# Cross attention with queries and keys in two tables that also hold maxima and bias, and products on TensorE that nothing reads

## The chip, the cores and the metric

One Trainium2 core runs the whole network in one launch. It has five engines with a queue of their own each: TensorE (PE, whose weight loads the profile calls PEld), VectorE (DVE), ScalarE (ACT), GpSimd (POOL) and SyncE (SP, which only issues DMAs here). Semaphores order them; an engine executes its queue in order, so an instruction that waits holds up all behind it. The metric is the device time of one execution in microseconds (us).

## The reference

The input x is 4 batches of 512 rows of 128 numbers; the context is 4 batches of 77 rows. Eight stages add to x one after the other: attention over the context, a mixture of experts (SwiGLU), attention over the context, a convolutional MLP, a windowed attention with a gate, a local transformer of 6 layers, attention over the context, a mixture of experts (GELU). The change concerns the three attentions over the context, which are all of this form (16 heads of 8 numbers, tau and delta per batch):

```python
q = _split_heads(query @ Wq.T + bq)
k = _split_heads(key @ Wk.T + bk)
v = _split_heads(value @ Wv.T + bv)
scores = jnp.einsum('bhqd,bhkd->bhqk', q, k)
scores = scores * tau[:, :, None, None] + delta[:, None, None, :]
scores = scores / jnp.sqrt(jnp.asarray(DK, scores.dtype))
p_attn = jax.nn.softmax(scores, axis=-1)
x = jnp.einsum('bhqk,bhkd->bhqd', p_attn, v)
x = x.transpose(0, 2, 1, 3).reshape(query.shape[0], -1, H * DK)
return x @ Wo.T + bo

x = x + _L0_xcond_ref(_layernorm(x, axis=-1), ctx_1024, ctx_1024, condB_tau[:, None], fside_BxS2_0, ...)
x = x + _L0_ffn_ref(_layernorm(x, axis=-1), ...)
```

## The kernel before

`CrossAttention` runs three times: attention 0 from the start to about 146 us, attention 1 from 305 to 466 (beside it the preparation of the convolution, `ConvMlp`), attention 3 from 2289 to 2417; its keys and values are made inside the last layer of the transformer. Between them lie the experts (146 to 305 and 2417 to 2560), convolution and windowed attention (466 to 576) and the transformer (576 to 2289).

An attention handles 8 windows w (`NW`) of 256 queries, two windows per batch of x, in 16 rounds q = 2w + rd (`NQ`). The 16 heads lie as four groups j of 32 partitions, four heads i of 8 lanes in each. Keys are spread (`v_spread`) into `kz`, where head i of a group has only its own 8 lanes, so a product over 32 lanes gives one head's scores. Four products over four groups of 32 rows can run side by side.

A window needs its softmax maxima before its exponentials. So scores are made twice. First as queries by keys: `pe_score` (L505: a bf16 product with 3 rows that writes the bias delta; L510: an fp32 product of 308 columns, four heads of 77 keys, on top) and `v_max` (L673) takes the maximum of each head. `pe_turn_max` (L522) turns the maxima and ACT copies them to `mT` (`a_max`, L744). Then as keys by queries: `pe_less` (L537, L541), the product and on top of it one with `pick` that subtracts the maximum; ACT exponentiates (L711, with delta as the bias of each key). `pe_weigh` (L559, L562) forms the weighted values and the sums, `v_divide` (L681, L686) divides, `pe_project` (L576) applies Wo and DVE adds the result to x (L617).

The loop in `tensor` sets PE's order: in round q the scores of the window w + 1 (the window ahead), less of round q, in the second round (rd = 1) the project of window w − 1, then weigh of round q − 1 and, in the second round, the turned maxima of w + 1. In three second rounds (q = 1, 5, 9, `batch`) the rows of a further batch are turned (`turn_rows`, L276), copied by ACT (`a_cols`, L733), multiplied by Wq (`pe_queries`, L487) and copied with tau and bias (`a_queries`, L738). DVE's order is written in `vector`: the maxima of the window ahead, divisions, additions, and in between steps of the normalisation (`norm_steps`, L242 to L257) of the rows that come next, which `fill` takes from a list, one at a time or all at once.

Delta comes to every partition in a broadcast of 154 KB, and class `Delta` splits it on DVE into three bf16 parts (L370 to L384). In attention 1, POOL's queue has the convolution's first products (`p_early`, L1583, 3.8 us) ahead of the memset of the value frame (`p_start`, L762), on which ACT's copy of the values waits. In `Experts`, PE makes routing products (`pe_route`), counts (`pe_count`, L998 to L1004) and an index of rows (L960), then waits for the first gather of rows.

## Time and profile before

| | |
|---|---|
| median of 3 runs | 2580.67 us (2577.85 to 2581.8) |
| the profiled execution | 2578.68 us, span 2576.8 us |
| mean granted clock of TensorE | 0.935 of 2.4 GHz |
| PE busy | 2253.4 us, 87% |
| DVE busy | 1922.1 us, 75% |
| ACT, POOL busy | 48%, 45% |

The span is the time from the first to the last recorded instruction; the profiled execution's own time is 1.9 us longer. Busy times say how full an engine is over all stages. What a stage waits for is read from the chain of waits: it is followed back from the last instruction, from each piece to what released it. The granted clock is 1.00 where TensorE runs at 2.4 GHz and 0.50 where it runs at 1.2.

### The profile page before, as it was taken

How to read it: one execution, taken by the hardware profiler on the slowest of the kernel's cores; microseconds unless marked ns; L12 is line 12 of the kernel's file. 1: busy time of each engine (PE TensorE's matmuls, PEld its weight loads, DVE VectorE, ACT ScalarE, POOL GpSimd, SP SyncE). 2: the span in 40 equal slices, each digit the busy share in tenths (PEclk: the TensorE clock that was granted, in tenths of full speed). 3: DMA queues.
4: the chain of work that ended last, by engine and by line, in shares of the span. 5: the costliest groups of instructions: out<-in, count | busy, mean ns of one | idle time of the engine just before them, and what ended most of it. 6: DMA issues, size and time to landing. Idle time of an engine off the chain costs nothing.

```text
span 2576.8 us, 83647 instructions
## 1 busy us (share of the span) xinstructions
PE 2253.4 (87%) x36400; PEld 1557.1 (60%) x36496; DVE 1922.1 (75%) x4241; ACT 1237.9 (48%) x2267; POOL 1161.4 (45%) x854
## 2 busy tenths in 40 slices
PE   6859778966999999999999999999999999879674
PEld 3537644443666766666767666766666676645464
DVE  4553376667998988988898989898989889455612
ACT  2423233333556556565565655656565655333231
POOL 1025410004666656565556656665656565210064
PEclk9969888887999999999999999999999999787788
DMA  7101200000111111012111211121111110120012
GB/s 246 65 19 36 55 16 1 1 10 20 35 32 35 53 41 42 22 35 65 44 31 35 65 31 31 31 65 35 40 35 31 35 40 23 47 84 6 13 35 76
DMA packets 62105, 107.09 MB, mean 42 GB/s; under 512 B 11604, under 2 KB 46687, under 8 KB 55212
## 3 DMA queue, kind: packets, MB, share of 16 engines
q1 hardware_dynamic: 57004, 93.45, 12.8%
q0 software_dynamic: 4736, 8.29, 1.5%
q8 instruction: 289, 4.73, 0.8%
q14 instruction: 76, 0.62, 0.1%
HBM read 42.70 MB, written 13.24 MB: 22 GB/s over the span
## 4 chain that ended last, share of the span: by engine, by line
PE 63%; DVE 15%; issue 9%; POOL 9%; ACT 2%; DMA 2%; SPq 1%; POOLq 0%; DVEq 0%; ACTq 0%
PE ps L2013 9%; PE ps L2116 6%; PE ps L2095 5%; POOL mem L2730 4%; PE ps L2034 4%; PE ps L2022 4%; PE ps L2057 4%; PE ps L2072 3%; PE ps L2175 3%; PE ps L2161 2%; POOL mem L2743 2%; PE ps L2152 2%; PE ps L1039 2%; PE ps L559 2%; PE ps L537 2%
## 5 line engine op out<-in xcount | busy, mean ns | idle before, releaser
L2730 POOL TENSOR_TENSOR mem<-mem 128x512 f32<-128x512 f32 x384 | 572.9, 1500 | 577.2 <-DVE mem L2290 573.7
L2013 PE MATMUL ps<-mem 128*128 128x512 f32 x768 | 382.7, 611 | 4.4 <-DVE mem L2290 2.0
L2569 ACT ACTIVATE mem<-ps 128x512 f32<-128x512 f32 x384 | 222.2, 604 | 155.4 <-PE ps L2034 154.8
L2548 ACT ACTIVATE mem<-ps 128x512 f32<-128x512 f32 x384 | 220.6, 598 | 124.7 <-PE ps L2013 85.0
L2285 DVE TENSOR_TENSOR mem<-ps,mem 128x512 f32<-128x512 f32 x384 | 258.4, 673 | 21.4 <-ACT mem L2548 21.2
L2290 DVE TENSOR_TENSOR mem<-ps,mem 128x512 f32<-128x512 f32 x384 | 260.8, 679 | 0.0
L2034 PEld LDWEIGHTS ps<-mem 128*128 128x128 f32 x1536 | 186.0, 143 | 109.5 <-issue 95.8
L2095 PEld LDWEIGHTS ps<-mem 64*64 64x64 f32 x12288 | 195.6, 136 | 82.7 <-issue 81.1
L2297 DVE TENSOR_REDUCE mem<-mem 128x16 f32<-128x1024 f32 x192 | 231.8, 1207 | 0.0
L2743 POOL TENSOR_TENSOR mem<-mem 128x1024 f32<-128x1024 f32 x96 | 182.3, 1899 | 95.9 <-DVE mem L2359 95.9
L2095 PE MATMUL ps<-mem 64*64 64x32 f32 x12288 | 208.3, 221 | 11.8 <-issue 9.5
L2034 PE MATMUL ps<-mem 128*128 128x128 f32 x1536 | 213.6, 276 | 2.3 <-POOL mem L2737 1.9
L2022 PE MATMUL ps<-mem 128*128 128x512 f32 x384 | 203.2, 611 | 9.7 <-ACT mem L2558 6.9
L2013 PEld LDWEIGHTS ps<-mem 128*128 128x128 f32 x768 | 132.0, 192 | 110.1 <-issue 90.9
L2737 POOL TENSOR_TENSOR mem<-mem 128x1024 f32<-128x1024 f32 x96 | 182.1, 1897 | 13.2 <-DVE mem L2332 13.2
L2116 PE MATMUL ps<-mem 128*128 128x128 f32 x1536 | 184.7, 280 | 2.4 <-ACT mem L2608 2.4
L2116 PEld LDWEIGHTS ps<-mem 128*128 128x128 f32 x1536 | 181.3, 197 | 8.3 <-issue 5.7
L2342 DVE TENSOR_REDUCE mem<-ps 128x8 f32<-128x512 f32 x192 | 131.1, 683 | 60.3 <-PE ps L2057 60.2
L711 ACT ACTIVATE mem<-ps,mem 77x512 f32<-77x512 f32 x192 | 115.5, 678 | 114.2 <-PE ps L541 114.2
L673 DVE TENSOR_REDUCE mem<-ps 128x8 f32<-128x616 f32 x96 | 76.3, 795 | 121.7 <-PE ps L510 121.7
L2057 PEld LDWEIGHTS ps<-mem 64*32 64x32 f32 x12288 | 128.6, 105 | 52.2 <-issue 52.2
L2057 PE MATMUL ps<-mem 64*32 64x64 f32 x12288 | 146.0, 226 | 9.6 <-issue 9.6
(294 smaller groups left out, 4160.3 us busy)
## 6 DMA issues: line engine op xcount, KB each, us to landing
mem<-mem SPq DMA_DIRECT2D x48, 768.0 KB, 5.8
mem<-in_Wqkv SPq DMA_DIRECT2D x6, 1536.0 KB, 6.5
mem<-mem SPq DMA_DIRECT2D x36, 256.0 KB, 3.5
y<-mem SPq DMA_DIRECT2D x8, 512.0 KB, 6.2
mem<-in_W12T SPq DMA_DIRECT2D x8, 512.0 KB, 7.5
mem<-y SPq DMA_DIRECT2D x16, 256.0 KB, 4.9
mem<-in_L3W SPq DMA_DIRECT2D x16, 256.0 KB, 5.5
mem<-in_L2Wo SPq DMA_DIRECT2D x6, 512.0 KB, 7.0
```

The costliest lines, as they stand in the source:

```text
L2013: e.matmul(self.K.ps[:, o, :], self.columns(u, bb), self.K.l2[l % 2]["Wqkv"][:, 512 * i:512 * i + 512], start=True, stop=True, skip_group_ ...
L2022: e.matmul(self.K.ps[:, k, :], self.columns(u, bb), self.K.l2[l % 2]["Wqkv"][:, 2048 + 512 * j:2560 + 512 * j], start=True, stop=True, ski ...
L2034: last = e.transpose(ps[:, o, 128 * c:128 * c + 128], self.T1[r % 2][k][:, h:h + 128], self.K.ident)
L2057: last = e.matmul(ps[row:row + 32, banks[odd], at:at + 64], self.qT[ur][64 * hp:64 * hp + 64, bb, c, 32 * wn:32 * wn + 32], self.kT[ur][64 ...
L2095: last = e.matmul(ps[64 * hp:64 * hp + 64, banks[wi], at:at + 32], src[keys, bb, 128 * c + 64 * hp:128 * c + 64 * hp + 64], self.PT[keys, ...
L2116: last = e.matmul(ps[:, k, 128 * bb:128 * bb + 128], self.oT[:, c, bb, :], self.K.l2[l % 2]["Wo"][:, c, :], start=c == 0, stop=c == 7, ski ...
L2285: e.tensor_tensor(h3(t1)[:, hh], src, bc(self.CT[:, t4, k, :], 1, 8), ALU.mult)
L2290: e.tensor_tensor(view(self.T2[:, 512 * j:512 * j + 512], "p (h a c) -> p h a c", h=8, a=2), swapped, bc(view(self.SN[:, t4, k, :], "p (a ...
L2297: e.tensor_reduce(self.ss[bb][:, H * k:H * k + H], h3(self.SQ), AX.X, ALU.add).then_inc(s("square_sums"), 1)
L2569: e.activation(to, view(self.K.ps[:, self.FEATURE[i], :], "p (c q) -> p c q", c=4), ACT.Copy).then_inc(s("placed"), 1)
L2730: e.tensor_tensor(t1[:, cols], t1[:, cols], self.T2[:, cols], ALU.add).then_inc(s("rotated"), 1)
L2743: e.tensor_tensor(p, p, bc(self.sms[g % 2], 2, 64), ALU.mult).then_inc(self.s("soft"), 1)
```

## The change

Wq and Wk become 128 by 256: two tables. The first holds heads 0 to 2 of each group on lanes 0 to 23, the second head 3 on lanes 0 to 7. Lanes 24 to 27 are for the four maxima: there the keys have −1 (as bias of Wk), the queries 0, to which DVE adds the turned maxima (`v_less`, a DVE addition of 128 by 2 by 256 in place, from PSUM). Lane 28 is the bias: the queries have 1, and the keys get delta by a product of one row (`bias_rows` by `delta`). So bias and maximum come with the scores themselves: `pe_score` has no bf16 products and takes 231 and 77 columns, `pe_less` has 8 products in place of 16, the exponentials have no bias, and the copy `a_max`, `pick`, `deltaT`, `dl3` and class `Delta` go. There are two key products and two query products, each with its copy, and `v_spread` has eight steps in place of four.

Products whose result nothing reads are added: 8 bf16 products of 32 by 256 after every less (`pe_beside`), and groups of 128 by 256 (`idle`): 100 in attention 1 ahead of the first turn, 14 ahead of the last project of each attention, 36, 56 and 88 in both mixtures of experts, 80 and 20 at the start of the transformer. POOL's `p_early` moves behind the first bias rows. Some addresses move.

```diff
+    def load_bias(self, e, sem):
+        e.dma_start(self.bias_rows[0:1], self.d["bias_rows"]).then_inc(sem, 16)
+        e.dma_start(self.delta[0:1], self.d["delta"].rearrange("(o b) l -> o (b l)", o=1)).then_inc(sem, 16)
...
+    def idle(self, e, k, n):
+        z = self.ident.bitcast(BF16)
+        for _ in range(n):
+            e.matmul(self.ps[:, k, 0:256], z[:, 0:128], z, start=True, stop=True, skip_group_check=True)
...
-class Delta:
...
-        e.wait_ge(K.s[self.name], 16)
-        v(e.tensor_scalar(dl1, dlf, SCALE8, None, ALU.mult))
-        for j in range(3):
-            e.wait_ge(v.sem, v.n)
-            v(e.tensor_copy(dlh[:, j], dl1))
...
-        e.wait_ge(*self.constants)
-        e.wait_ge(*s.at("keys", 1))
+        e.wait_ge(*s.at("keys", 2))
+        if self.arrive:
+            K.idle(e, 2, 100)
         self.pe_turn_rows(e, 0)
-        self.pe_queries(e, 0)
+        self.pe_queries(e, 0, 0)
+        self.pe_queries(e, 0, 1)
...
             if batch:
-                self.pe_queries(e, q // 4 + 1)
+                self.pe_queries(e, q // 4 + 1, 0)
             if q < self.NQ:
                 self.pe_less(e, q)
+                self.pe_beside(e)
+            if batch:
+                self.pe_queries(e, q // 4 + 1, 1)
             if ahead:
                 self.pe_score(e, w + 1, 2 * rd + 1)
+            if rd == 1 and w == self.NW:
+                K.idle(e, 0, 14)
             if rd == 1 and 1 <= w <= self.NW:
                 self.pe_project(e, w - 1)
...
+        e.wait_ge(*self.constants)
+        self.pe_keys(e, 0)
...
+        e.wait_ge(*s.at("keys", 1))
+        self.pe_keys(e, 1)
+    def pe_keys(self, e, n):
+        K, o = self.K, self.K.ps[:, 7, 0:B * L]
+        e.matmul(o, self.w["Wk"][:, 128 * n:128 * n + 128], view(K.ctxT, "p b l -> p (b l)"), start=True, stop=False,
+                 skip_group_check=True)
+        e.matmul(o, K.bias_rows[0:1], K.delta[0:1], start=False, stop=True, skip_group_check=True).then_inc(self.s("keys_mm"), 1)
...
+        if n:
+            e.wait_ge(*s.at("queries", 2 * b + 1))
+        e.matmul(K.ps[:, 7, :], self.w["Wq"][:, 128 * n:128 * n + 128], K.chunk(b), start=True, stop=True,
...
-        for x in range(2):
-            j = 2 * (k % 2) + x
-            p = slice(32 * j, 32 * j + 3)
-            e.matmul(K.ps[:, first + x, 0:4 * L], K.ones3[p, 0:128], view(K.dl3[p, b], "p h l -> p (h l)"), start=True,
-                     stop=False, skip_group_check=True)
-        for x in range(2):
-            j = 2 * (k % 2) + x
-            p = slice(32 * j, 32 * j + 32)
-            last = e.matmul(K.ps[:, first + x, 0:4 * L], self.qT[p, b % 2, 128 * t:128 * t + 128],
-                            view(self.kz[p, b], "p h l -> p (h l)"), start=False, stop=True, skip_group_check=True)
+        for n, heads in enumerate((slice(0, 3), slice(3, 4))):
+            cols = slice(L * heads.start, L * heads.stop)
+            for x in range(2):
+                j = 2 * (k % 2) + x
+                p = slice(32 * j, 32 * j + 32)
+                last = e.matmul(K.ps[:, first + x, cols], self.qT[p, n, b % 2, 128 * t:128 * t + 128],
+                                view(self.kz[p, b, heads], "p h l -> p (h l)"), start=True, stop=True, skip_group_check=True)
...
-                e.matmul(K.ps[0:L, 2 + j, 256 * x:256 * x + 256], self.kz[p, b, i, :], self.qT[p, b % 2, cols], start=True,
-                         stop=False, skip_group_check=True)
-            for j in range(4):
-                p = slice(32 * j, 32 * j + 32)
-                last = e.matmul(K.ps[0:L, 2 + j, 256 * x:256 * x + 256], K.pick[p, i, :], self.mT[w % 2][p, :], start=False,
-                                stop=True, skip_group_check=True)
+                last = e.matmul(K.ps[0:L, 2 + j, 256 * x:256 * x + 256], self.kz[p, b, i, :], self.qT[p, i // 3, b % 2, cols],
+                                start=True, stop=True, skip_group_check=True)
...
+    def pe_beside(self, e):
+        z = self.K.ident.bitcast(BF16)
+        for _ in range(8):
+            e.matmul(self.K.ps[96:128, 2, 0:256], z[:, 0:32], z, start=True, stop=True, skip_group_check=True)
...
+            if rd == 0 and w < self.NW:
+                self.v_less(e, w)
...
+            e.tensor_tensor(self.kz[:, b, 0:3], bc(self.kTs[:, 0, b * L:b * L + L], 1, 3), bc(heads[:, 0:3], 2, L),
+                            ALU.mult).then_inc(self.s("keys_spread"), 1)
...
+    def v_less(self, e, w):
+        s, q = self.s, self.qT[:, :, w // 2 % 2, 256 * (w % 2):256 * (w % 2) + 256]
+        e.wait_ge(*s.at("max_turn", w + 1))
+        e.tensor_tensor(q, q, bc(self.K.ps[:, 7, 0:256], 1, 2), ALU.add).then_inc(s("max_cols"), 1)
...
+        self.a_queries(e, 0, 0)
+        self.a_queries(e, 0, 1)
         if self.early:
             after(e, self.before)
-        self.a_max(e, 0)
...
+                if batch and j == 2:
+                    self.a_queries(e, q // 4 + 1, 1)
...
-                             bias=self.deltaB[0:L, w // 2:w // 2 + 1]).then_inc(s("exped"), 1)
-            if rd == 1 and ahead:
-                self.a_max(e, w + 1)
...
-            if self.beside:
-                self.beside.p_early(e)
...
+            if b == 0 and self.beside:
+                self.beside.p_early(e)
...
             self.pe_route(e, b)
             if b == B - 2:
                 self.pe_turn(e, b + 1)
+        K.idle(e, 4, 36)
         e.wait_ge(K.s["constants"], 1)
         e.wait_ge(*s.at("one_hot", 1))
         self.pe_count(e)
+        K.idle(e, 4, 56)
...
         last.then_inc(s("index"), 1)
+        K.idle(e, 4, 88)
         e.wait_ge(*self.weights_loaded)
         self.pe_in(e, 0)
...
+        K.idle(e, 6, 80)
         for bb in range(2):
             self.pe_turn_x(e, 0, bb)
...
             self.pe_values(e, 0, n)
+        K.idle(e, 4, 20)
...
-        self.attention.delta.sync(e)
-        e.dma_start(K.deltaT[0:L], K.d["deltaT"]).then_inc(K.s["again"], 16)
-        e.dma_start(K.pick, K.d["pick"]).then_inc(K.s["again"], 16)
+        K.load_bias(e, K.s["again"])
...
+def by_sets(w, most):
+    out = np.zeros((w.shape[0], 2, 4, 32), np.float32)
+    heads = w.reshape(-1, 4, 32)
+    out[:, 0, :, 0:24], out[:, 1, :, 0:8] = heads[:, :, 0:24], heads[:, :, 24:32]
+    out[..., 24:28] = most
+    return out.reshape(-1, 256)
```

How the order moves on PE, in round q = 1 of attention 0 (rd = 1, a batch round), from the turned rows to the scores that follow. Before (L505 and L510 scores, L487 queries, L537 and L541 less):

```order
L276 MATMUL ps<-mem 128x128 x4
L505 MATMUL ps<-mem 128x308 x2
L510 MATMUL ps<-mem 128x308 x2
L487 MATMUL ps<-mem 128x512
L537 MATMUL ps<-mem 77x256 x4
L541 MATMUL ps<-mem 77x256 x4
```

After (L286 turned rows, L496 scores, L476 queries, L523 less, L552 the products beside it):

```order
L286 MATMUL ps<-mem 128x128 x4
L496 MATMUL ps<-mem 128x231 x2
L496 MATMUL ps<-mem 128x77 x2
L476 MATMUL ps<-mem 128x512
L523 MATMUL ps<-mem 77x256 x8
L552 MATMUL ps<-mem 32x256 x8
L476 MATMUL ps<-mem 128x512
L496 MATMUL ps<-mem 128x231 x2
```

The second query product stands behind less and the products beside it, and ahead of the next scores; before, L537 and L541 came twice and the scores followed.

On DVE at the end of attention 0, between the last normalisation steps for the experts (L226, L229, L257) and casts of constants. Before:

```order
L226 SCALAR_TENSOR_TENSOR mem<-mem 128x4
L229 SCALAR_TENSOR_TENSOR mem<-mem 128x4
L257 TENSOR_SCALAR mem<-mem 128x128 x4
L2852 CAST mem<-mem 128x128
L2854 CAST mem<-mem 128x128
```

After (the same steps are L230, L233, L261; L673 is now `v_less`):

```order
L230 SCALAR_TENSOR_TENSOR mem<-mem 128x4
L233 SCALAR_TENSOR_TENSOR mem<-mem 128x4
L261 TENSOR_SCALAR mem<-mem 128x128 x4
L673 TENSOR_TENSOR mem<-mem,ps 128x2x256
L2851 CAST mem<-mem 128x128
```

The addition of the last window's maxima stands behind the whole normalisation; before, the copy of these maxima was in ACT's queue.

## Rows read from the trace of the kernel before

**Rows 1.** The page: chain by engine, and the group of a DVE addition.

```profile
PE 63%; DVE 15%; issue 9%; POOL 9%; ACT 2%; DMA 2%; SPq 1%; POOLq 0%; DVEq 0%; ACTq 0%
...
L2285 DVE TENSOR_TENSOR mem<-ps,mem 128x512 f32<-128x512 f32 x384 | 258.4, 673 | 21.4 <-ACT mem L2548 21.2
```

**Rows 2.** Chain of waits, two batch rounds: start us, us on the chain, what.

```profile
99.74 2.00 PE ps L487 x2
...
377.46 1.05 PE ps L487 x2
```

**Rows 3.** Busy time by stretch, fourteen half-clock stretches: five of them and the sum.

```profile
core 0: us, PE busy (x) PEld busy (x) DVE busy (x) ACT busy (x) POOL busy (x), PEclk, DMA share, GB/s
97.20:103.80 6.60, 6.57 (x32) 3.21 (x36) 0.80 (x1) 1.37 (x2) 1.09 (x1) 0.50 0.00 0
145.00:197.00 52.00, 23.52 (x119) 19.17 (x120) 24.61 (x113) 8.26 (x13) 17.42 (x15) 0.51 0.12 22
...
394.60:401.00 6.40, 6.40 (x56) 3.90 (x52) 3.48 (x14) 0.38 (x1) 0.00 (x0) 0.50 0.00 0
...
2322.80:2329.60 6.80, 6.80 (x62) 4.36 (x58) 1.45 (x4) 0.38 (x1) 1.09 (x1) 0.50 0.01 2
2350.00:2360.30 10.30, 10.30 (x88) 5.91 (x90) 4.07 (x16) 1.40 (x4) 0.00 (x0) 0.50 0.09 25
...
sum 243.40, PE 138.63 PEld 91.78 DVE 121.04 ACT 37.68 POOL 59.39; mean PE 9.90 PEld 6.56 DVE 8.65 ACT 2.69 POOL 4.24
```

**Rows 4.** Busy time by stretch: two pauses of PE, and what follows the first.

```profile
115.70:116.80 1.10, 0.07 (x2) 0.00 (x1) 1.07 (x4) 0.93 (x2) 0.00 (x0) 1.00 0.00 0
117.00:128.00 11.00, 10.94 (x158) 6.64 (x155) 6.51 (x14) 4.06 (x8) 0.00 (x0) 1.00 0.09 25
2347.60:2348.80 1.20, 0.04 (x2) 0.04 (x4) 1.10 (x4) 1.13 (x2) 0.00 (x0) 1.00 0.00 0
```

**Rows 5.** Chain of waits, from 104 to 128 in attention 0.

```profile
104.80 0.13 PE ps L505 x2
...
118.27 0.57 PE ps L559 x8
118.84 0.43 PE ps L562 x8
...
125.52 1.77 DVE mem L681
```

**Rows 6.** Chain of waits, start of attention 0.

```profile
9.90 3.95 DMA mem<-in_delta
...
19.14 1.37 PE ps L469 x2
...
29.30 0.79 ACT mem L738
```

**Rows 7.** Timeline, start of attention 1: start us, us, instruction, [idle before <-what ended it].

```profile
326.26 3.79 POOL L1583 TENSOR_TENSOR mem<-mem 128x512 f32<-128x512 f32 x3 [13.55 <-DMA mem<-in_cvb]
...
331.88 0.76 ACT L728 ACTIVATE mem<-ps 77x128 f32<-77x128 f32 x4 [24.14 <-POOL mem L762]
...
336.13 0.46 PE L505 MATMUL ps<-mem 3*128 3x308 bf16 x4 [0.87 <-ACT mem L738]
```

**Rows 8.** Timeline, end of attention 0.

```profile
132.24 0.38 ACT L744 ACTIVATE mem<-ps 128x256 f32<-128x256 f32 x1 [1.80 <-PE ps L522]
...
134.10 1.12 DVE L257 TENSOR_SCALAR mem<-mem 128x128 f32<-128x128 f32 x4
```

**Rows 9.** Timeline of PE, routing and first gather of the first experts.

```profile
152.11 3.42 PE L987 MATMUL ps<-mem 128*128 128x8 f32 x16
...
188.25 1.09 PE L1018 MATMUL ps<-mem 128*128 128x128 f32 x4 [10.97 <-DMA mem<-x,mem]
```

**Rows 10.** Timeline, start of the transformer.

```profile
578.51 1.00 POOL L2647 MEMSET mem<- 128x512 f32 x2
...
586.00 1.94 PE L276 MATMUL ps<-mem 128*128 128x128 f32 x8 [10.68 <-DVE mem L257]
...
615.18 5.77 PE L2034 MATMUL ps<-mem 128*128 128x128 f32 x32
```

More of the change, by code:

```diff
@@ L144, in __init__ @@
         self.ctxk = tile3(B, D)
-        self.pick = tile3(4, L)
-        self.deltaT = words(B)
-        self.dl3 = view(words(2 * 4 * L).bitcast(BF16), "p (a b c) -> p a b c", a=B, b=4)
+        self.bias_rows = words(128)
+        self.delta = words(B * L)
         self.xweights("0")
@@ L289, in __init__ @@
         self.K = K
-        self.delta = Delta(K, "delta", K.late)
         self.ends = [(K.s["first_cleared"], 4), (K.s["tau_scaled"], 1)]
@@ L398 @@
     NQ = 2 * NW
-    TOTALS = dict(keys_mm=1, values_mm=1, keys=1, values=4, query_bias=1, value_frame=2, keys_spread=B, rows=NT, row_bias=B,
-                  rows_turned=B, cols=B, queries_mm=B, queries=B, scored=4 * NW, maxed=4 * NW, max_turn=NW, max_cols=NW,
+    TOTALS = dict(keys_mm=2, values_mm=1, keys=2, values=4, query_bias=2, value_frame=2, keys_spread=2 * B, rows=NT, row_bias=B,
+                  rows_turned=B, cols=B, queries_mm=2 * B, queries=2 * B, scored=4 * NW, maxed=4 * NW, max_turn=NW, max_cols=NW,
                   lessened=4 * NQ, exped=4 * NQ, weighed=NQ, att=NW, projected=NW, added=NW)
@@ L413, in __init__ @@
         self.oz = tile3(4, 32)
-        self.bqs = words(B)
-        self.deltaB = words(B)
-        self.qT = tile3(2, S)
+        self.bqs = tile3(2, B)
+        self.qT = tile4(2, 2, S)
         self.mx = [tile3(2, 128) for _ in range(2)]
-        self.mT = [words(256) for _ in range(2)]
         self.rcp = words(256)
@@ L423, in __init__ @@
         self.pt = [tile4(4, 2, 256) for _ in range(3)]
-        assert pt_where or m.at <= K.late - 1024
-        self.delta = Delta(K, "delta3", m.at) if early else None
+        assert pt_where or m.at <= K.late
         self.constants = (K.s["again"], 32) if early else (K.s["first"], 128)
@@ L519, in pe_turn_max @@
         else:
-            e.wait_ge(*s.at("queries", w + 1))
+            e.wait_ge(*s.at("queries", 2 * w + 2))
         for t in range(2):
@@ L638, in v_start @@
         self.extra = iter(())
-        if self.delta:
-            self.delta.vector(e)
         e.wait_ge(K.s["xw" + self.n], 128)
         e.wait_ge(v.sem, v.n)
-        e.tensor_tensor(self.bqs, bc(self.w["bq"][:, 0], 1, B), K.tauB, ALU.mult).then_inc(s("query_bias"), 1)
+        for n in range(2):
+            e.tensor_scalar(self.bqs[:, n, :], K.tauB, self.w["bq"][:, n:n + 1], K.heads[:, 4:5], ALU.mult,
+                            ALU.add).then_inc(s("query_bias"), 1)
         v(e.memset(self.oz[0:L], 0.0))
@@ L718, in a_start @@
         e.wait_ge(K.s["xw" + self.n], 128)
-        e.wait_ge(*self.constants)
-        e.activation(self.deltaB[0:L], K.deltaT[0:L], ACT.Copy, scale=SCALE8)
-        e.wait_ge(*s.at("keys_mm", 1))
-        e.activation(self.kTs, ps[:, 7, 0:B * L], ACT.Identity, bias=self.w["bk"]).then_inc(s("keys"), 1)
+        self.a_keys(e, 0)
         e.wait_ge(*s.at("values_mm", 1))
@@ L728, in a_start, with a_keys @@
             e.activation(vz[0:L, :, :, i, 8 * i:8 * i + 8], pv[:, :, :, i, :], ACT.Copy).then_inc(s("values"), 1)
+        self.a_keys(e, 1)
+    def a_keys(self, e, n):
+        s = self.s
+        e.wait_ge(*s.at("keys_mm", n + 1))
+        e.activation(self.kTs[:, n], self.K.ps[:, 7, 0:B * L], ACT.Identity, bias=self.w["bk"][:, n:n + 1]).then_inc(s("keys"), 1)
     def a_cols(self, e, b):
@@ L1967, in tensor @@
         self.next.pe_start(e)
-        freed[7], freed[6] = [following.at("keys", 1)], [following.at("values", 4)]
+        freed[7], freed[6] = [following.at("keys", 2)], [following.at("values", 4)]
         for bb in range(2):
@@ L2903, in _ @@
                 stage.sync(e)
-            for name, count in (("first", 128), ("xw0", 128), ("delta", 16), ("later", 192), ("zero", 128), ("moe0", 256),
+            for name, count in (("first", 128), ("xw0", 128), ("later", 192), ("zero", 128), ("moe0", 256),
                                 ("xw1", 128), ("small", 128), ("l2_0", 144), ("l2_1", 144), ("l2f", 112 * DEPTH),
-                                ("kept", 16), ("back", 16), ("moe3", 288), ("xw3", 128), ("delta3", 16), ("again", 32),
+                                ("kept", 16), ("back", 16), ("moe3", 288), ("xw3", 128), ("again", 32),
                                 ("put0", 432), ("put1", 432), ("put2", 288), ("rows_stored", 128)):
@@ L2930, in constants @@
     start = hidden | (j < 32)
+    r = p % 32
+    heads = np.stack([(r // 8 == i) | (r == 24 + i) for i in range(3)] + [(r < 8) | (r == 27), r == 28], 1) | (r == 28)[:, None]
+    heads = heads.astype(np.float32)
     return dict(
```

97 lines of the change are left out of this document (33 added, 64 removed).

## Prediction

> **What bounds the kernel now.** TensorE (PE) makes up 63% of the chain that ended last, DVE 15% [rows 1]. So I read the chain of waits first, for what each stage waits on, and then the granted clock by stretch, because PE's time depends on it: a query product takes 2.00 us at the half clock and 1.05 at the full one [rows 2]. Fourteen stretches in or beside the stages that the change touches run at the half clock (1.2 GHz); they hold 138.63 us of PE work [rows 3]. At 2.4 GHz that work would take half, 69 us less. Where the chain runs over DVE or a DMA in between, the saving is lost; I put about four fifths on the path, 55 us. That is the largest prize in the profile.
>
> What stands before a drop: a pause with 0.04 us of PE work in 1.2 us comes shortly before the half clock from 2350.0 [rows 3, 4], whereas a pause with 0.07 us of work in 1.1 leaves the clock full for the following 11 us [rows 4]. In a steady window (12 us) PE runs without a gap through scores, project, weigh, turned maxima, scores, less, scores, weigh; then DVE's reciprocal (1.77 us), its product and its maximum hold up the next scores, and the second round's less fills most of that wait [rows 5].
>
> **A. Starts of the attentions.** Attention 0 waits until 13.85 for the broadcast of delta, then for DVE's split of it; PE starts at 19.14 [rows 6]. Both vanish. The last table is issued near 9.3 and, with a landing time like delta's 3.95 [rows 6], is there by about 13.2: −5.9. Added at half clock: a second key product (1.37 [rows 6]), two one-row bias products (a shape no row shows; between the 0.46 of a row-poor bias pair at half clock in the next attention [rows 7] and the 1.37 of a key product; I take 0.65 each, a product over the same columns with the overlap that its neighbours show), a second query product with its copy, 2.00 + 0.79 [rows 2, 6], and 0.8 for the second copy of keys, half hidden behind the values, and the DVE addition: 5.9 to 7.5. I take +1. Attention 1: POOL's three products of the convolution (3.79 us) stand ahead of the memset on which the values wait, so the values start at 331.88 and the scores at 336.13 [rows 7]. With the memset first, the keys are done near 316. The 100 filler products then stand ahead of the turn. One has 256 bf16 columns; a pair over 308 columns, side by side, takes 0.13 us [rows 5], so one filler takes 0.11 at the full clock and 0.21 at the half: 100 of them end 10.7 to 21.3 us later, at 327 to 337. If the clock rises after 6.6 us of dense work, as it did at 103.8 [rows 3], they end near 329, and the turn and two queries with copies at full clock reach the scores near 334.5 (before 336.13); the scores and maxima behind them save another 1.5. I take −3, bounds −6 to +7. Attention 3: its key products lie on the path inside the transformer, where the second with two bias rows adds 1.3 to 2.5 (half to all of the price above, by the clock), and the second query product with its copy 1.05 + 0.79: +4. **Sum +2**, bounds −4 to +14.
>
> **B. Second query product.** In nine rounds (three per attention) a second product of 1.05 us joins the round [rows 2]. By the first order excerpt it stands behind less and the fillers, where PE paces everything: 1.05, two changes of tile form at 0.14 (the first L559 group takes 0.57, the next group of that size 0.43 [rows 5]), 0.2 for the wait on the first copy, less 0.1 for bias products that go: 1.4 each, 12.6; some rounds at half clock add 1.4. **+14**, bounds +9 to +22.
>
> **C. The other rounds.** A less round loses eight pick products (two of its four groups, each 0.43 like the 256-column groups of weigh [rows 5]): −0.86. The eight fillers "beside" it cost 8 × 0.11 = +0.86 if they queue. Two more changes of tile form, +0.28. The scores lose the bias pair (0.13 [rows 5]) and gain a split into 231 and 77 columns, −0.1 each, three on the path. Less now waits for a DVE addition of 512 columns (0.67 for that size on DVE [rows 1]) where it waited for a copy of 0.38 [rows 8]; the scores cover most, +0.15. Only the first round of a window is on the path; in the second the wait for DVE hides all of this, and if that cover were gone another 0.28 would count. +0.2 for each of about 21 windows: **+4**, bounds −13 (fillers truly beside) to +9.
>
> The trace shows a changed tile form at 0.14 more, 0.57 against 0.43 [rows 5]. The Trainium skill ("TensorEngine Tiling (Array Packing)", Key Properties) says that changing the tiling mode drains TensorE, and this row agrees. By that rule each filler group between less and the scores pays twice, which speaks against this change; without it C would be −2.
>
> **D. Ends of the attentions.** On DVE the addition for the last window stands behind the whole normalisation for the next stage (second order excerpt). Before, ACT copied the maxima at 132.24 and less ran 0.43 later; DVE's normalisation ends at 135.2 [rows 8], so the addition ends near 136 and less of round 14 runs 3.3 later. In attention 1 the part ahead of it is longer by the convolution's quantisation, some two more groups of the size of L257's 1.12 [rows 8], partly waited for already; in attention 3 it is the same: I take +4.5 and +3.3. Nothing else is ready on PE meanwhile, since weigh and project stand behind less in its queue; ACT's exponentials of the round before cover about 0.3 of each. **+10**, bounds +5 to +20, the upper end if the new pause drops the clock.
>
> **E. Pauses in steady windows.** Less with fillers and switches fills the wait for DVE by about 0.2 us more, so pauses of 1.2 us shrink to the size that the clock survived [rows 4]. The drops at 394.6, 2322.8 and 2350.0 hold 6.40 + 6.80 + 10.30 = 23.5 us of PE work [rows 3]; half of it is 11.7. I count two thirds: **−8**, bounds −12 to 0.
>
> **F. Pauses around the experts.** Fourteen fillers cover the pause ahead of the last project; project, turns and routing products at the full clock would save up to 4.3 us in each of two mixtures. But the routing products of 8 columns kept PE dense for 3.42 us in a stretch whose mean clock is 0.51 [rows 3, 9], so I count a third of this. The 88 fillers after the index take 9.4 to 18.8 us where PE waits 10.97 for the gather [rows 9]; the gate products behind it would run at the full clock, up to 3 us per mixture, unless the next gather is late instead. **−9** with 3 for the 36 and 56 fillers ahead of them, bounds −17 to +8 (fillers at the half clock end after the gather has landed).
>
> **G. Transformer.** PE waits 10.68 us until 586.00; POOL's last memset ends at 579.5 [rows 10], and then the 80 fillers can start: 6.4 us at the half clock are 30, the other 50 take 5.3, so the turn starts near 591, +5. The products behind it give back 2.5 at the full clock. The 20 fillers stand ahead of L2034 (32 products in 5.77, most at the half clock [rows 10]); they delay it by 2 to 4 and give back about 1.5. **+4**, bounds −4 to +10.
>
> **Sum.** 2 + 14 + 4 + 10 − 8 − 9 + 4 = +17 on the profiled execution's 2578.68: 2595.7. That execution lies 2.0 below the median of the three runs; halving that difference, I forecast **2597**.
>
> **Rivals.** R1, faster: the fillers keep TensorE at 2.4 GHz through pauses and rounds. Then the whole 55 us comes back, and A to D with G still cost about 34: 2578.7 + 34 − 55 = 2558. For it: the half-clock stretches begin behind a pause or a thin stretch, and fillers are put into most of these. Against: PE still pauses where DVE prepares rows (ahead of 97.2), and the fillers themselves start at the half clock. It decides once more than 34 us on the path is cured. The Trainium skill ("TensorE: Matmul & The Clock Gate", Why this matters for your kernels) advises against idle gaps between bursts of matmuls; by that rule R1 is the outcome, 2558. The trace bears it out in part: the pause of 1.2 us stands before a drop, that of 1.1 does not [rows 4]. R2, no change: the fillers beside less lie on 32 lanes that the 77 lanes of less leave free and cost nothing; C becomes −13: 2597 − 17 = 2580. Against: no row shows products of two tile forms side by side. R3, much slower: the fillers never raise the clock. At 0.21 each they outlast their pauses: 100 by 8 us more than in A, 88 by 8 in each mixture, 80 by 6 more, the small ones by 5; E and F (17) go: 2597 + 17 + 35 = 2649. Against: the rise at 103.8 [rows 3].
>
> **How the numbers follow.** Forecast 0.46, R1 0.28, R2 0.16, R3 0.10. A measurement can tell about 0.2% (5.2 us) from no change. The forecast's own range is 2582 to 2614. R1 spreads over 2545 to 2574, R2 over 2574 to 2586. The range 2556 to 2620 leaves out R3 and a part of R1. Slower: 0.45 of the forecast, R3 and 0.03 of R2, 0.58. Same: 0.13, most of R2 and the forecast's edge. Faster: R1 and 0.01 of R2, 0.29.
>
> **What would show it.** A: the first PE instruction near 13 us; the first scores of attention 1 near 334.5. B: two query rows of 1.05 per batch round. C: steady windows of 12.1 to 12.5 us with the beside group in the chain at 0.86 (R2: not in it). D: less of round 14 behind a DVE row, about 4 us after the turned maxima. E, F: the granted clock of the counterparts of [rows 3] (R1: near 1.0 in all; R3: lower than now). G: the turn at the transformer's start 5 us later against POOL's memsets. The forecast falls if the beside group is missing from the chain, or if more than half of the 138.63 us is gone.

## The result and the profile after

The change makes the kernel slower: 2621.17 us (median of 7, 2610.48 to 2625.68) against 2579.4 (median of 8), a ratio of 1.0148 [1.0123, 1.0172]. The direction was forecast, the size was not: +18 us forecast, +38 to +42 measured, and the median lies 1 us above the range. The profiled execution took 2616.98 us with a span of 2615.2, 38.4 above before. The page after:

```profile
span 2615.2 us, 84561 instructions
PE 2350.7 (90%) x36852; PEld 1631.5 (62%) x36948; DVE 1938.6 (74%) x4254; ACT 1222.9 (47%) x2255; POOL 1164.0 (45%) x854
PE 64%; DVE 15%; issue 8%; POOL 8%; ACT 2%; DMA 1%; SPq 0%; POOLq 0%; DVEq 0%; ACTq 0%
```

PE is 97 us busier. The mean granted clock rose from 0.935 to 0.953, so the engine is better clocked and later all the same. The groups of the new instructions (busy us, mean ns, idle before them and what ended it):

```profile
L281 PE MATMUL ps<-mem 128*128 128x256 bf16 x602 | 82.2, 306 | 5.0 <-POOL mem L2648 4.3 <-ACT mem L730 0.6
...
L523 PE MATMUL ps<-mem 32*77 32x256 f32 x768 | 60.8, 428 | 18.5 <-DVE mem L673 18.2
...
L552 PE MATMUL ps<-mem 128*32 128x256 bf16 x384 | 57.0, 298 | 0.0
...
L476 PE MATMUL ps<-mem 128*128 128x512 f32 x48 | 31.8, 750 | 5.1 <-ACT mem L740 2.9 <-ACT mem L735 2.2
```

L281 are the fillers of the pauses, L552 those beside less. Less (L523) waits 18.2 us in all for DVE's addition, where its counterpart L537 waited 1.4 us for ACT's copy.

Where the 38.4 us lie, from the start times of three kinds of rows in both traces: DVE's reciprocals (one per window), POOL's last scatter of the first experts, and the first turned rows of a stage. The last column adds up the terms of the forecast by place.

| place | before | after | difference | forecast |
|---|---|---|---|---|
| start to first reciprocal, attention 0 | 55.8 | 59.9 | +4.1 | +2.6 |
| its windows, to the last reciprocal | 87.6 | 98.8 | +11.2 | +7.3 |
| to the last scatter of the first experts | 168.1 | 161.1 | −6.9 | −4.5 |
| to the first reciprocal, attention 1 | 52.4 | 56.7 | +4.3 | −1.4 |
| its windows | 98.6 | 106.1 | +7.5 | +6.2 |
| to the transformer's first turn | 123.5 | 125.0 | +1.4 | +5.0 |
| transformer, to attention 3's first turn | 1703.7 | 1716.5 | +12.8 | +0.9 |
| to the first reciprocal, attention 3 | 27.6 | 33.3 | +5.8 | +3.4 |
| its windows | 95.5 | 98.7 | +3.2 | +1.6 |
| to the end of the span | 164.1 | 159.1 | −5.0 | −4.5 |

A second profile of the same changed kernel (span 2608.5 us) has these times again within 0.7 us, but for two of them: the first reciprocal of attention 1 comes 52.9 us behind the last scatter (+0.5 and not +4.3), and the transformer takes 1712.8 us (+9.1 and not +12.8).

**A steady window.** The chain of waits in attention 0, before and after, from the second group of scores to the third:

```profile
62.96 0.23 PE ps L505 x2
63.19 0.52 PE ps L510 x4
63.71 0.43 PE ps L537 x8
64.14 0.43 PE ps L541 x8
64.57 0.43 PE ps L537 x8
65.01 0.43 PE ps L541 x8
65.44 0.09 PE ps L505 x2
65.53 0.52 PE ps L510 x4
```

```profile
66.74 0.37 PE ps L508 x2
67.11 0.77 PE ps L496 x8
...
67.89 1.10 PE ps L523 x16
68.99 0.98 PE ps L552 x8
69.97 0.77 PE ps L496 x8
```

Every piece is on PE. The split scores take 0.77 each (before 0.75 and 0.61, bias included), and the first group, behind the wait for DVE, 0.84 (before 0.82), so they are longer than before where the forecast had each 0.1 shorter. Less takes 1.10 and the products beside it 0.98: 2.08 together, against 0.86 + 0.86 and 0.28 for the changes of form in the forecast. A window with nothing else in it goes from 12.17 to 12.73 us.

**An end.** PE's timeline, the counterpart of [rows 8]:

```profile
142.50 0.44 PE L508 MATMUL ps<-mem 128*128 128x128 f32 x2
146.62 1.43 PE L523 MATMUL ps<-mem 32*77 32x256 f32 x16 [3.69 <-DVE mem L673]
...
469.58 2.00 PE L523 MATMUL ps<-mem 32*77 32x256 f32 x16 [6.80 <-DVE mem L673]
```

The wait of 3.69 us for the addition behind the normalisation is there as forecast; it is there again before 2443.95, also with 3.69. In attention 1 (the last line) it is 6.80. These three are 14.2 of the 18.2 us.

**The clock.** Busy time by stretch, counterparts of [rows 3] (the last but one column group: PEclk, DMA share, GB/s):

```profile
158.50:200.00 41.50, 34.71 (x299) 29.16 (x296) 25.30 (x111) 4.78 (x7) 10.54 (x9) 0.88 0.08 17
315.00:332.00 17.00, 16.39 (x55) 8.93 (x56) 10.17 (x44) 1.81 (x6) 6.46 (x6) 0.51 0.55 158
...
2360.00:2398.00 38.00, 35.63 (x426) 22.54 (x426) 24.46 (x71) 13.48 (x26) 1.28 (x1) 1.00 0.03 9
2400.00:2410.00 10.00, 7.97 (x38) 4.31 (x38) 2.67 (x9) 2.45 (x4) 1.27 (x1) 0.50 0.00 0
```

Around the first experts it is 0.88 instead of 0.51, and in attention 3 the drop inside a steady window is gone (2360 to 2398 at 1.00; before, 2350 to 2360.3 at 0.50). But 315 to 332 is the surprise: PE was busy 16.39 of 17 us and stayed at the half clock.

**The start of attention 1**, PE and POOL, counterpart of [rows 7]:

```profile
315.01 1.38 PE L460 MATMUL ps<-mem 128*128 128x308 f32 x2
316.31 1.39 PE L462 MATMUL ps<-mem 1*128 1x308 f32 x2
...
326.05 13.77 PE L281 MATMUL ps<-mem 128*128 128x256 bf16 x100 [0.61 <-ACT mem L730]
...
339.66 0.60 PE L286 MATMUL ps<-mem 128*128 128x128 f32 x4
```

The one-row bias product costs as much as a whole key product (1.39 against 1.38), keys and values fill PE until 325, and the 100 fillers begin at 326.05. POOL's last scatter is issued at 319.88, so the turn comes 19.8 us behind it; before it came 13.6 us behind (311.47 to 325.05).

In the second profile of the same kernel the half clock ends sooner and the turn comes 16.8 us behind the last scatter (320.81):

```profile
318.20:328.50 10.30, 9.58 (x33) 5.20 (x32) 6.03 (x26) 1.17 (x5) 4.80 (x4) 0.50 0.42 118
...
324.93 12.80 PE L281 MATMUL ps<-mem 128*128 128x256 bf16 x100 [0.72 <-ACT mem L730]
337.57 0.60 PE L286 MATMUL ps<-mem 128*128 128x128 f32 x4
```

Of the ten profiles with the 100 fillers, six have the turn at 16.8 or 16.9, three at 18.2, and only the first one at 19.8.

**The transformer's start**, PE, counterpart of [rows 10]:

```profile
596.69 11.10 PE L281 MATMUL ps<-mem 128*128 128x256 bf16 x80 [4.34 <-POOL mem L2648]
607.62 1.04 PE L286 MATMUL ps<-mem 128*128 128x128 f32 x8
```

The 80 fillers take 11.10 us, as worked out (11.7), and delay the turn.

### The profile page after: what moved, and what is told of

It is laid out like the page before. It is cut to its first block, busy times and chain, and to the rows that moved or that the text cites. A ratio compares the mean times of both kernels' runs of the same rounds, so it can differ in the third digit from the quotient of the medians.

```text
span 2615.2 us, 84561 instructions
## 1 busy us (share of the span) xinstructions
PE 2350.7 (90%) x36852; PEld 1631.5 (62%) x36948; DVE 1938.6 (74%) x4254; ACT 1222.9 (47%) x2255; POOL 1164.0 (45%) x854
## 4 chain that ended last, share of the span: by engine, by line
PE 64%; DVE 15%; issue 8%; POOL 8%; ACT 2%; DMA 1%; SPq 0%; POOLq 0%; DVEq 0%; ACTq 0%
PE ps L2014 9%; PE ps L2117 5%; PE ps L2096 5%; PE ps L2023 4%; POOL mem L2731 4%; PE ps L2035 4%; PE ps L2058 4%; PE ps L2073 3%; PE ps L2176 2%; PE ps L2162 2%; PE ps L2153 2%; PE ps L1039 2%; POOL mem L2744 2%; PE ps L281 2%; PE ps L496 2%
## 5 line engine op out<-in xcount | busy, mean ns | idle before, releaser
L2035 PEld LDWEIGHTS ps<-mem 128*128 128x128 f32 x1536 | 183.1, 141 | 110.2 <-issue 94.7
L2035 PE MATMUL ps<-mem 128*128 128x128 f32 x1536 | 210.8, 273 | 2.3 <-POOL mem L2738 1.9
L2014 PEld LDWEIGHTS ps<-mem 128*128 128x128 f32 x768 | 132.1, 192 | 110.3 <-issue 91.4
L712 ACT ACTIVATE mem<-ps 77x512 f32<-77x512 f32 x192 | 99.0, 591 | 202.9 <-PE ps L523 202.9
L2117 PE MATMUL ps<-mem 128*128 128x128 f32 x1536 | 181.8, 276 | 2.5 <-ACT mem L2609 2.5
L2117 PEld LDWEIGHTS ps<-mem 128*128 128x128 f32 x1536 | 178.4, 194 | 8.4 <-issue 5.7
```

The costliest lines, as they stand in the source:

```text
L2014: e.matmul(self.K.ps[:, o, :], self.columns(u, bb), self.K.l2[l % 2]["Wqkv"][:, 512 * i:512 * i + 512], start=True, stop=True, skip_group_ ...
L2035: last = e.transpose(ps[:, o, 128 * c:128 * c + 128], self.T1[r % 2][k][:, h:h + 128], self.K.ident)
L2117: last = e.matmul(ps[:, k, 128 * bb:128 * bb + 128], self.oT[:, c, bb, :], self.K.l2[l % 2]["Wo"][:, c, :], start=c == 0, stop=c == 7, ski ...
```

## Experiments

All ratios are to the kernel before, measured on the same chip. The changed kernel stands at 1.0148 [1.0123, 1.0172]; a further single run of it gave 1.011. So ratios of two variants that lie less than some 0.4% apart don't tell them apart, and there I go by the stages of their profiles.

**The second query product ahead of the products beside less.**

```diff
                 self.pe_less(e, q)
-                self.pe_beside(e)
             if batch:
                 self.pe_queries(e, q // 4 + 1, 1)
+            if q < self.NQ:
+                self.pe_beside(e)
```

> The changed kernel with one exchange: in the three batch rounds of each attention the second query product stands ahead of the eight products beside less, not behind them. Theory: in the changed kernel project waits in these rounds for ACT's copy of the second query product (0.79 us, in the chain at 78.11 and 114.10), because both use the same bank; with 0.98 us of products behind the query product the copy is covered. Nine rounds by 0.9 us: about 8 us less than the changed kernel, so about 1.2% over the kernel before instead of 1.5%. Rival: the copy stands behind two exponentials in ACT's queue and comes no earlier; then no difference (within 2 us).

Measured 2610.44 us, 1.0123 [1.0091, 1.0154]. Chain of waits in the batch round of attention 0, in the changed kernel and then in this one:

```profile
77.02 1.07 PE ps L476 x2
...
78.11 0.79 ACT mem L740
78.90 0.14 issue
79.04 0.68 PE ps L564 x4
```

```profile
75.34 1.03 PE ps L524 x16
76.38 1.06 PE ps L477 x2
77.43 0.98 PE ps L553 x8
78.41 0.77 PE ps L497 x8
79.18 0.64 PE ps L565 x4
```

The copy is gone from the chain, and project still starts 2.80 us after the second query product instead of 2.02, since the 0.98 us now stand behind it. From the end of less to project it is 2.8 against 3.0: 0.2 us per round. The scores (0.77) had covered most of the copy already. My reason falls: nine rounds by 0.2 are within the rival's 2 us, though not for the rival's reason. The windows of attention 0 took 99.5 us, not less than 98.8. What this run's profile is faster by lies mostly in the transformer (6.3 us over before instead of 12.8), which the exchange doesn't touch.

**The last addition ahead of the normalisation.**

```diff
-            if rd == 0 and w < self.NW:
+            if rd == 0 and w < self.NW - 1:
                 self.v_less(e, w)
...
                     if w + 2 == self.NW:
+                        self.v_less(e, w + 1)
                         self.fill(999)
```

> The changed kernel with DVE's addition for the last window of each attention ahead of the rest of the normalisation (in round 13) instead of behind it. Theory: at these three places less waits 3.7 us and more for DVE (3.69 at 146.62 and 2443.95 of the changed kernel), and the clock drops behind that pause; without the wait 4.8 + 5 + 4.8 us go: 13 to 16 us less than the changed kernel. Rival: the normalisation now ends later and holds up the last divisions, so that the wait only moves: 0 to 5 us less.

Measured 2613.57 us, 1.0133 [1.0094, 1.0172]. PE in the end of attention 0:

```profile
150.07 1.10 PE L523 MATMUL ps<-mem 32*77 32x256 f32 x16 [0.78 <-DVE mem L674]
158.06 0.71 PE L564 MATMUL ps<-mem 128*128 128x128 f32 x4 [2.17 <-DVE mem L686]
```

The wait of less fell from 3.69 to 0.78, but the normalisation now stands ahead of the division, project waits 2.17 us for it, and the clock drops behind that pause (0.66 mean in the following 10 us). The last two windows together take 22.0 instead of 22.5 us in attention 0, 25.6 instead of 26.6 in attention 1, 18.6 instead of 22.5 in attention 3, the only end where the clock held. The rival was right: the wait mostly moved.

**No products beside less**, and then four instead of eight.

```diff
                 self.pe_less(e, q)
-                self.pe_beside(e)
```

> The changed kernel without the eight products beside less (nothing reads them). Theory: they cost their 0.98 us in the first round of each window and in the batch rounds, 24 + 9 places, less the clock that they hold: 15 to 30 us less than the changed kernel, steady windows of about 11.8 us instead of 12.73. Rival A: they run beside other work: less than 3 us difference. Rival B: without them TensorE's granted clock falls inside the rounds (from 1.00 to well below, in stretches such as 62 to 100 and 120 to 140), and the kernel is as slow or slower.

```diff
-        for _ in range(8):
+        for _ in range(4):
             e.matmul(self.K.ps[96:128, 2, 0:256], z[:, 0:32], z, ...)
```

> The changed kernel with 4 products beside less instead of 8. Theory: steady windows take 12.3 instead of 12.73 us where the clock stays full, but the thinner rounds let it fall in some windows, as without the eight (16 to 17 us per window): between the two, 2610 to 2635 us. Rival: four hold the clock as well as eight; then 10 us less than the changed kernel in the same rounds.

Without them 2635.56 us, 1.021 [1.0175, 1.0245]; with four 2639.16 in a single run. Busy time in a like stretch of attention 0: the changed kernel, without the products, with four:

```profile
60.00:101.00 41.00, 38.17 (x458) 24.27 (x456) 27.37 (x77) 14.42 (x27) 1.28 (x1) 1.00 0.15 52
```

```profile
60.00:104.00 44.00, 40.02 (x356) 24.54 (x352) 24.30 (x69) 12.30 (x23) 1.27 (x1) 0.70 0.15 54
```

```profile
62.00:103.00 41.00, 38.11 (x345) 22.24 (x346) 21.81 (x55) 12.39 (x23) 1.27 (x1) 0.75 0.09 30
```

Rival B, and the most instructive run: the products cost 0.98 us on the chain and still pay, since without them the clock falls to 0.70 in the rounds and most windows take 15 to 17 us. The mean granted clock of all four runs without them is 0.919 to 0.926, against 0.948 to 0.955 with them. Four don't hold it either (18.5 and 17.1 us in two windows).

What differs ahead of the drop is PE's pause for DVE once per window. The scores behind that pause, in the changed kernel, without the products, with four:

```profile
63.39 0.84 PE L496 MATMUL ps<-mem 32*128 32x231 f32 x8 [0.91 <-DVE mem L666]
```

```profile
62.16 0.84 PE L495 MATMUL ps<-mem 32*128 32x231 f32 x8 [1.89 <-DVE mem L665]
```

```profile
65.38 0.84 PE L496 MATMUL ps<-mem 32*128 32x231 f32 x8 [1.35 <-DVE mem L666]
```

The clock fell 1.4 us behind the pause of 1.89, and behind that of 1.35 too; it stayed behind 0.91, and in the kernel before behind 1.03. No run separates the longer pause from the smaller number of products. Either way the eight make up for the products that the tables took away: sixteen less products stood in the place of eight, and the rounds of the kernel before ran at 1.00 without fillers [rows 4]. The eight are no guarantee: in the profile without the 80 products (below) attention 0 lost the clock behind such a pause all the same, and its windows took 106.5 us instead of 98.8.

**The transformer's fillers**: both left out, both added to the kernel before, and one group left out at a time.

```diff
-        K.idle(e, 6, 80)
...
-        K.idle(e, 4, 20)
```

> The changed kernel without the 80 and 20 products at the transformer's start. Theory: the 80 outlast the pause by about 5 us and the 20 cost 2; about 5 us less. The transformer's six layers, which the change does not touch, took 12 us more in the changed kernel's profile than before, spread over the layers; if that comes from run to run, or from something else in the change, it stays in some runs here. Rival: the fillers set the state in which the layers run; then 15 to 20 us less than the changed kernel, with the layers as long as before.

> The kernel before with only the 80 and 20 products at the transformer's start added (nothing reads them). Theory: they move the first turn of the transformer about 5 us back and make its six layers longer by 6 to 13 us, as in the four profiles that had them (6.3 to 12.8 over the kernel before, against 0.6 without them): 10 to 18 us slower than the kernel before. Rival: the longer layers come from the rest of the change and the profile without them was a lucky one; then only 3 to 6 us slower, layers as before.

> The changed kernel without the 80 products ahead of the transformer's first turn; the 20 stay. Theory: the 20 stand on PE's path inside the first layer, and the layers stay 6 to 13 us longer than before (first turn to the first turn of attention 3, 1703.7 us before), while the first turn comes 4 to 5 us earlier: about 2606 to 2612 us. Rival (scatter): layers 0 to 6 us longer with no relation to which group is there.

> The changed kernel without the 20 products after the values of the transformer's first layer; the 80 stay. Theory: the layers are back to within 4 us of before, because nothing of the change is left inside them: about 2606 to 2612 us. Rival (scatter, or the 80): layers 6 to 13 us longer although the 20 are gone.

> The changed kernel once more, for a second profile. Theory: the transformer's layers are again 6 to 13 us longer than before, with half-clock stretches of 3 us at the same places (762, 1175, 1588 in the first profile), since the places go with the program. Rival: run to run scatter; other places and another length.

Ratios: without both 1.0108 [1.0073, 1.0142]; the kernel before with both 1.002 [1.0001, 1.0039]; without the 80 1.0107 [1.0086, 1.0128]; without the 20 1.0119 [1.0052, 1.0186]; the changed kernel again 2610.3 us in a single run. From first turn to attention 3's first turn, over the 1703.7 us of before: without both +0.6, without the 80 +17.0, without the 20 +6.1, the changed kernel again +9.1 (first +12.8), the kernel before with both +2.5. The second profile of the changed kernel has its 3 to 4 us half-clock stretches inside the layers at other places but for one (1168, 1755, 1892, 2028), so the program alone doesn't set them. The kernel before with both speaks against the theory that these fillers alone make the layers longer. With one group left out the layers are still longer than before, whichever it is; but one profile each, against 12.8 and 9.1 for one and the same program, can't rule a share of either out.

The longer part can be narrowed down. Between the turned rows at 696.38 and those at 2081.19 (716.77 and 2115.77 in the changed kernel) no instruction of the attentions and no filler stands, and there alone the changed kernel is 14.2 us longer. Its second profile is 8.1 longer; the four variants of the kernel before are 2.4 to 5.6 longer, so the profile of before is itself a short one. The half clock holds 10.2 us of it against 3.4 before, which can cost 3.4 us at most. The rest isn't explained by the clock.

**Early addition and no transformer fillers.**

```diff
-            if rd == 0 and w < self.NW:
+            if rd == 0 and w < self.NW - 1:
...
-        K.idle(e, 6, 80)
...
-        K.idle(e, 4, 20)
```

> The changed kernel with DVE's addition of the last window ahead of the normalisation and without the 80 and 20 products of the transformer. Theory: both gains add: 4 to 12 from the ends, 5 from the turn, and layers as long as before: about 2595 to 2602, still slower than the kernel before, because the rounds (0.55 us per window), the second query products (1.5 us each) and the starts remain. Rival: the layers take 6 to 13 us more as in the other profiles of the changed kernel, without these fillers too: about 2605 to 2610.

Measured 2604.39 us, 1.0082 [1.0065, 1.01]: near the rival's 2605 in the total, with layers of +4.4, between the theory's 0 and the rival's 6 to 13. It is the fastest form with the tables that I ran, and still slower than the kernel before.

**No 100 products in attention 1.**

```diff
-        if self.arrive:
-            K.idle(e, 2, 100)
```

> The changed kernel without the 100 products at the start of attention 1. Theory: there they end 6 us after the rows are ready (turn at 339.66, 19.8 us after POOL's last put, against 13.6 before); without them the turn comes 6 us earlier, but two query products and the first scores run at the half clock, which costs 3 to 5 us: 1 to 3 us less than the changed kernel. Rival: the full clock is worth more than the delay: slower than the changed kernel by 2 us or more.

Measured 2608.28 us, 1.0095 [1.0078, 1.0113]. The turn comes 15.1 us after the last scatter, the first reciprocal 54.1. Against the first profile of the changed kernel (19.8 and 56.7) that is 2.6 us less, as the theory said. But that profile has the latest turn of the ten: in the second one the two are 16.8 and 52.9, so against it the start without the 100 is 1.2 us later. It runs at the half clock until 360, and the first window behind it loses the clock again (15.7 us instead of 12.9). Start and windows of attention 1 take 163.1 us without the 100, against 162.8 and 158.8 in the two profiles with them. In this stage the rival is nearer; the total doesn't show it (1.0095, and 1.011 and 1.0148 with the 100). Whether the 100 pay stays open.

**Fillers without tables**: the kernel before with the 14, 36, 56 and 88 products; then POOL's convolution products moved as well; then also 60 products ahead of attention 1's first turn.

```diff
+        K.idle(e, 4, 36)
         e.wait_ge(K.s["constants"], 1)
...
+        K.idle(e, 4, 56)
...
+        K.idle(e, 4, 88)
         e.wait_ge(*self.weights_loaded)
...
-            if self.beside:
-                self.beside.p_early(e)
             self.p_start(e)
...
+            if b == 0 and self.beside:
+                self.beside.p_early(e)
```

> The kernel before with only the 14, 36, 56 and 88 products added ahead of the last project and in the two mixtures of experts (nothing reads them). Theory: as in the changed kernel the two mixtures gain 6.4 and 4.5 us and the ends of the attentions 0.5 each: 9 to 14 us faster than the kernel before. Rival: the gain in the changed kernel came from the denser rounds that stand ahead of the mixtures there; then under 4 us.

> The kernel before with the expert fillers (14, 36, 56, 88) and with POOL's three convolution products of attention 1 moved behind the first bias rows, as in the changed kernel. Theory: the values of attention 1 no longer wait for the memset behind these products (331.88 before), the columns can follow the turn (326.1) at once: 5 us less than with the fillers alone, about 17 us less than the kernel before. Rival: the convolution's products then hold up its own stage or the bias rows, and the gain is under 2 us.

> The same with 60 products (nothing reads them) ahead of the first turn in attention 1. Theory: PE pauses 14.3 us there (311 to 325 before); 60 products of 0.21 fill most of it and let turn, queries and first scores run at the full clock: another 3 us less. Rival: as in the changed kernel the clock rises late and the products overrun the rows: no gain or a loss of up to 5 us.

Measured: 2570.46 us, 0.9958 [0.9936, 0.998]; with the moved products 2556.15, **0.9904 [0.9887, 0.9921]**; with the 60 as well 2567.18, 0.9938 [0.9917, 0.9959]. PE, POOL and ACT in the second of these:

```profile
175.22 11.07 PE L276 MATMUL ps<-mem 128*128 128x256 bf16 x88
186.66 0.63 PE L1028 MATMUL ps<-mem 128*128 128x128 f32 x4 [0.37 <-DMA mem<-x,mem]
...
307.50 1.83 POOL L769 MEMSET mem<- 77x2048 f32 x1
...
309.42 0.76 ACT L735 ACTIVATE mem<-ps 77x128 f32<-77x128 f32 x4 [6.09 <-POOL mem L769]
...
319.68 1.09 PE L281 MATMUL ps<-mem 128*128 128x128 f32 x4 [12.02 <-DVE mem L257]
```

The 88 products end 0.37 us before the gather lands, and the gate products behind run at the full clock. The memset follows the last scatter at once, the values end 9.5 us before the turn, and the columns no longer wait (scores at 324.46, 18.2 us after the last scatter against 24.7 before). So two parts of the change, without the tables, beat both kernels: 26 us under the kernel before. Not all of it is theirs. In the profiles the mixtures give 7.0 and 5.2 us and the start of attention 1 6.4; another 7.9 lies in attention 3's windows (87.6 us instead of 95.5), where the two half-clock drops of before are missing. These windows also took 87.6 us in the kernel before with only the transformer's fillers, and 95.4 with only the expert fillers, so the drops come and go.

With the 60 products it is slower again. In attention 1 the start takes 1.3 us more, and the first window behind it 17.6 us instead of 12.4, because the clock drops there (352 to 369 at the half). The 60 end 3.48 us before the turn can begin, and the clock falls 1.7 us after the turn's start. The remaining 5 to 11 us lie in the layers and in attention 3's windows, which the 60 don't touch.

## Why the prediction was wrong

In the first profile the layers came out 12 us above the forecast, C 9, the starts (A) 8 and D 5; about 12 us came back elsewhere.

- **B was right.** A batch round grew by 2.06 us, 0.55 of it as in any window: 1.5 against 1.4 for the second query product.
- **C was mis-sized.** +0.2 per window became +0.55 (12.17 to 12.73), about 13 us in 24 windows against 4. The step that failed is the scores' term: three groups on the path were to be 0.1 shorter each, and together they are 0.20 longer (2.18 to 2.38 us). The bias pairs that went had taken 0.30, 0.23 and 0.09 (priced at 0.13 each), but a group of 231 and 77 columns takes 0.77 to 0.84 where its product of 308 took 0.52. Less and its fillers came out near their price: 2.08 us against 2.00 with the changes of form. The 0.15 put on waiting for DVE's addition isn't in a steady window's chain. That the fillers queue, and don't run beside, was right, so R2 fell. Not foreseen at all was that the tables need them.
- **D was right in mechanism and too small.** Less waited 3.69 us (forecast 3.3) in two ends and 6.80 (forecast 4.5) in attention 1, and the clock dropped behind: beyond the common 0.55, +4.3 in attentions 0 and 3 and +6.6 in attention 1, 15 us against 10. The waits are the same within 0.02 us in every profile that has this order and the eight products.
- **A failed in attention 1.** "If the clock rises after 6.6 us of dense work" was the step: PE was dense from 315 on and was still at the half clock at 331, and the bias product cost 1.39 instead of 0.65. The keys ended 6.1 us after the last scatter, the fillers at 339.6. +2.2 instead of −3. In the second profile the clock rose at 328.5, behind 10.3 us at the half clock, and the start came out at −1.6: most of the miss in the time was that one execution, but the step fails in both. In attention 0 the first PE instruction came at 12.40 as forecast, and the rest cost 1 us more than worked out; in attention 3 the start cost +3.7 where 1.8 of the +4 had been put, the rest of the +4 being meant for the key products inside the layers.
- **E came out at its number, F was right.** The windows with the drops at 394.6, 2322.8 and 2350.0 lost 2.2, 3.0 and 4.2 us beyond the common cost: −9 against −8. The first is there in all five profiles without the tables. The other two, 7.2 of the 9 us, are missing in two of these five, so that part is luck of the profile compared. The two mixtures gave −6.9 and −5.0 against −9, and they gave nearly the same without the tables. The last row of an attention's chain gave another 3.2 in attention 1, where the half clock from 455 is gone.
- **G failed for the layers.** The turn came 4.6 us later against POOL's last memset, as worked out, but the six layers took another 12.8, where the key products in the last one had been given 1.9 and the 20 fillers had been counted against a gain. Their length scatters: 3.0 to 17.0 over before in nine profiles with the tables and some or all of the transformer's fillers, 0.6 and 4.4 in two with the tables and none, −2.6 to 3.4 in four variants of the kernel before. The clock is a small part of it. The cause stays open.

R1 didn't happen. Stretches around the experts and three windows did come back to 2.4 GHz, but 315 to 332, 345 to 359, 420 to 431 and 2400 to 2410 ran at the half clock still, and the costs (A to D with G) came to some 67 us instead of 34. The Trainium skill's advice against gaps ("TensorE: Matmul & The Clock Gate", Why this matters for your kernels) agrees with the experts: pauses of 5.07, 7.49 and 10.97 us stood there before, 1.53 at most after, and the clock went from 0.51 to 0.88. In the rounds without their fillers the clock fell behind pauses of under 2 us already. As a rule for a total it did not hold here, since products that close a gap cost their own time wherever they end on the path.

## What to carry to other kernels

Filling a pause with products pays where they end close to the end of the pause and something heavy on PE stands behind it: 88 products that ended 0.37 us ahead of a gather paid. 60 that left 3.48 us of the pause empty did not, and 80 that overran theirs delayed the stage (with the 20 they cost the kernel before 0.2%). Removing dense work from PE can cost more than it saves, because the clock may fall with it. One profile of a kernel is one throw: stages that no edit touched differed by up to 14 us between profiles, so a gain is read in its own stage and from more than one profile. Before adding a dependence on another engine, list what is queued ahead on that engine in its last round, where leftovers are drained; moving one instruction may only pass the wait on.

## What the runs showed that I had not expected

- A product of one row by 308 columns in fp32 takes 1.39 us at the half clock, as much as one of 128 rows (1.38).
- PE busy for 16.39 of 17 us, with fp32 products of one row and of 128 rows, then fillers, stayed at the half clock (0.51). In a second profile of the same program the clock fell 2.7 us later behind the same wait of 2.32 us, and the stage's first result came 3.8 us sooner.
- Rounds with PE busy 40.02 of 44 us ran at a mean clock of 0.70; with 8 more products per round 38.17 of 41 at 1.00. The pause once per window was 1.89 us in the first and 0.91 in the second.
